# The last row group of a graph attention layer: x times the row sum in PSUM ahead of the projection, and a norm taken from the bank

## The chip, the cores and the metric

The kernel runs on the 8 cores of one Trainium2 chip, each on 512 of the 4096 rows and without talk between the cores. The metric is the device time of the slowest core in microseconds (us), the median of several runs.

## The reference, cut to what matters

One attention layer over a graph, a residual and a layer norm without weights:

```python
q = x @ Wq.T + bq;  k = key @ Wk.T + bk;  v = value @ Wv.T + bv
scores = q @ k.T / sqrt(4096)
s = scores * adj
s = where(abs(s) < 1e-5, -1e9, s)
prob = softmax(s, axis=-1)
z = x + (prob @ v) @ Wm.T + bm
out = (z - mean(z)) / sqrt(var(z) + 1e-5)       # over the 512 columns
```

All tensors are float32; x, key and value are 4096 x 512, adj is 4096 x 4096, the weights are 512 x 512.

## The kernel before

Each core holds its 512 rows as four groups of 128 (G = 4), the 512 features as four chunks of 128 (C = 4). Every float32 matmul is made of three on split operands: a rounded high part and the remaining low part (`times`, lines 250 to 256: high x high, high x low, low x high). ACT rounds the high parts, DVE subtracts to get the low ones.

The program is written out by hand, engine by engine, in one block per engine; the order of the code is the order on the engine, and semaphores carry all dependences (`wait_ge`, `then_inc`). SP issues nearly all loads and stores. The stages:

1. Queries, then queries times Wk (`qp`), so that the keys need no projection.
2. Scores, 32 tiles of 128 keys by 512 rows. PE adds them on top of a bias row that ACT has copied into the PSUM banks ahead (`seed`, semaphore `seeded`; these matmuls have no start flag). DVE multiplies by adj, ACT takes the magnitude, DVE masks and tracks the maximum.
3. Wv and Wm are multiplied into one matrix (`wvm`), so that the value projection and the output projection are one.
4. DVE subtracts the maximum, ACT takes exp, the result is split, and PE adds up 32 tiles of value times p into banks 0 to 3 (`O_BANKS`): the unnormalized output, transposed. DVE adds up p into `sums`; POOL's all-reduce makes row sums of it; DVE takes its own rows' part out (line 711), reduces it to 128x4 (line 714) and inverts it (`rinv`, line 716).
5. The end. ACT rounds the four chunks of the output (`o_h`, line 477), DVE subtracts (`o_l`, line 516). PE projects group after group (line 364 and on) in five parts, `OUT_PARTS`: groups 0, 1 and 2 whole into banks 7, 4 and 6, group 3 in two halves of 256 columns into banks 5 and 0. Ahead of that `y` holds x plus the bias row. For every part DVE makes y = bank x rinv + y (`residual`, line 726) and its statistics (`statistics`, line 733), and for every group the mean and variance (`moments`, line 737). The statistics have one extra triple whose last value is epsilon x 512, so the aggregate gives variance plus epsilon. POOL raises it to the power -0.5 (line 503). Groups 0 to 2 are scaled by ACT (line 481) with a shift that POOL computes (line 506) and stored by SP (line 243). Group 3 is scaled by DVE alone, both halves one after the other (line 753); SP stores the first half (line 245), ACT the second (line 484).

Of the kernel before, what the change touches and what calls it, by code (L numbers as in the profile page):

```python
# [16 lines left out]
ALU = mybir.AluOpType  # L17
ACT = mybir.ActivationFunctionType
AX = mybir.AxisListType
# [8 lines left out]
D = 512  # L28
ROWS = N // CORES
G = ROWS // P  # L30
C = D // P
# [14 lines left out]
EPS = 1e-5  # L46
# [20 lines left out]
WHOLE, HALVES = slice(0, D), (slice(0, D // 2), slice(D // 2, D))  # L67
OUT_PARTS = [(0, WHOLE, 7), (1, WHOLE, 4), (2, WHOLE, 6), (3, HALVES[0], 5), (3, HALVES[1], 0)]
STATS, EPS_TUPLE = 6, 3
STAT_WIDTH = 2 * STATS + EPS_TUPLE  # L70
EPS_AT = (STATS, STATS, STATS, 2 * STATS)


# [4 lines left out]
def gnn_attention(nc, xw, x, adj, Wk, Wv, WmT, keyT, value, biases, bm, ident_in, out):  # L78
# [5 lines left out]
    with ExitStack() as ctx:  # L84
        def sb(name, shape, dt=F32, where=ctx):
            return where.enter_context(nc.sbuf_tensor(name, [P] + shape, dt))

        def sem(name):
            return ctx.enter_context(nc.semaphore(name))

        bank = ctx.enter_context(nc.psum_tensor("bank", [P, BANKS, W], F32))
# [4 lines left out]
        bias_c = sb("bias_c", [3, C])  # L96
        bk_scaled, bq_bk = sb("bk_scaled", [C]), sb("bq_bk", [C])
        bq_bk_sum = sb("bq_bk_sum", [1])
        rinv = sb("rinv", [G])
        stats, mean_var = sb("stats", [G, STAT_WIDTH]), sb("mean_var", [G, 2])  # L100
        minus_half, rs, shift = (sb(n, [G]) for n in ("minus_half", "rs", "shift"))

# [14 lines left out]
        wvm_h, wvm_l = sb("wvm_h", [C, D], F32R), sb("wvm_l", [C, D], F32R)  # L117
# [16 lines left out]
        y = sb("y", [G, D])  # L134
# [29 lines left out]
        wvm_done, wvm_hi, wvm_lo = sem("wvm_done"), sem("wvm_hi"), sem("wvm_lo")  # L164
        vb_part = sem("vb_part")
        vb_spread, xb_done = sem("vb_spread"), sem("xb_done")
# [3 lines left out]
        summed, row_sums, rinv_done = sem("summed"), sem("row_sums"), sem("rinv_done")  # L170
        own_sums = sem("own_sums")
        o_done, o_hi, o_lo = sem("o_done"), sem("o_hi"), sem("o_lo")

        projected, y_done, stats_done = sem("projected"), sem("y_done"), sem("stats_done")
        var_ready, half_set, eps_set = sem("var_ready"), sem("half_set"), sem("eps_set")
        root_done, shift_ready = sem("root_done"), sem("shift_ready")
        scaled, normed = sem("scaled"), sem("normed")

        block = ctx.enter_context(nc.Block())

# [69 lines left out]
        def _(pe):  # L250
            def times(dst, a, b, start, stop):

                (ah, al), (bh, bl) = a, b
                pe.matmul(dst, ah, bh, start=start, stop=False, skip_group_check=True)  # L254
                pe.matmul(dst, ah, bl, start=False, stop=False, skip_group_check=True)  # L255
                return pe.matmul(dst, al, bh, start=False, stop=stop, skip_group_check=True)  # L256

            def cols(k):
                return slice(k * P, (k + 1) * P)
# [102 lines left out]


            for k, (g, out_cols, to) in enumerate(OUT_PARTS):
                for d in range(C):
                    if k == 0:
                        pe.wait_ge(o_lo, d + 1)
                    mm = times(bank[:, to, out_cols], (o_h[:, d, cols(g)], o_l[:, d, cols(g)]),
                               (wvm_h[:, d, out_cols], wvm_l[:, d, out_cols]), d == 0, d == C - 1)
                mm.then_inc(projected, 1)  # L370

        @block.scalar
        def _(act):
# [101 lines left out]
            for d in range(C):  # L475
                act.wait_ge(o_done, d + 1)
                act.activation(o_h[:, d], bank[:, O_BANKS[d]], ACT.Copy).then_inc(o_hi, 1)

            for g in range(G - 1):
                act.wait_ge(shift_ready, g + 1)  # L480
                act.activation(y[:, g], y[:, g], ACT.Identity, bias=shift[:, g:g + 1],
                               scale=rs[:, g:g + 1]).then_inc(normed, 1)
            act.wait_ge(scaled, 2)
            act.dma_start(out_t[:, G - 1, HALVES[1]], y[:, G - 1, HALVES[1]]).then_inc(last_stored, 16)
            act.wait_ge(last_stored, 16)

# [23 lines left out]
        def _(dve):  # L510
# [168 lines left out]
            for w in range(1, len(VALUE_UNITS)):  # L679
# [14 lines left out]
                if X_UNIT <= w < X_UNIT + G:  # L694

                    g = w - X_UNIT
# [4 lines left out]

            dve.memset(stats[:], 0.0).then_inc(eps_set, 1)
            dve.wait_ge(eps_set, 1)
            for g in range(G):
                dve.memset(stats[:, g, EPS_AT[g] + EPS_TUPLE - 1:EPS_AT[g] + EPS_TUPLE], EPS * D).then_inc(eps_set, 1)
            dve.wait_ge(summed, len(VALUE_UNITS) - 2)
            dve.tensor_tensor(sums[:, 0], sums[:, 0], sums[:, 1], ALU.add).then_inc(summed, 1)
# [2 lines left out]
            row_sum_g = row_sum.rearrange("p (g k) -> p g k", k=P)  # L710
            dve.tensor_tensor(row_sum_g, row_sum_g, ident[:].unsqueeze(1).broadcast_to([P, G, P]),
                              ALU.mult).then_inc(own_sums, 1)
            dve.wait_ge(own_sums, 1)
            dve.tensor_reduce(rinv[:], row_sum_g, AX.X, ALU.add).then_inc(own_sums, 1)
            dve.wait_ge(own_sums, 2)
            dve.reciprocal(rinv[:], rinv[:]).then_inc(rinv_done, 1)
            for d in range(C):
                dve.wait_ge(o_hi, d + 1)
                minus_hi(o_l[:, d], bank[:, O_BANKS[d]], o_h[:, d]).then_inc(o_lo, 1)
# [2 lines left out]
            def residual(k):  # L722

                g, c, src = OUT_PARTS[k]
                dve.wait_ge(projected, k + 1)
                dve.scalar_tensor_tensor(y[:, g, c], bank[:, src, c], rinv[:, g:g + 1], y[:, g, c], ALU.mult,  # L726
                                         ALU.add).then_inc(y_done, 1)

            def statistics(k):
                g, c, _ = OUT_PARTS[k]  # L730
                first = (k - g) * STATS
                dve.wait_ge(y_done, k + 1)
                dve.bn_stats(stats[:, g, first:first + STATS], y[:, g, c]).then_inc(stats_done, 1)  # L733

            def moments(g, parts_done):
                dve.wait_ge(stats_done, parts_done)
                dve.bn_aggr(mean_var[:, g], stats[:, g, 0:EPS_AT[g] + EPS_TUPLE]).then_inc(var_ready, 1)

# [3 lines left out]
            for g in range(G - 1):  # L742
                residual(g)
                statistics(g)
                moments(g, g + 1)
            residual(G - 1)
            statistics(G - 1)
            residual(G)
            statistics(G)
            moments(G - 1, G + 1)  # L750
            dve.wait_ge(root_done, G)
            for half in HALVES:
                dve.tensor_scalar(y[:, G - 1, half], y[:, G - 1, half], mean_var[:, G - 1, 0:1], rs[:, G - 1:G],
                                  ALU.subtract, ALU.mult).then_inc(scaled, 1)


# [40 lines left out]
```

## Time and profile before

| | us |
|---|---|
| median of 3 runs (231.79, 232.0, 265.08) | 232.0 |
| the profiled execution | 231.32 |
| its span on the slowest core, core 0 | 229.5 |
| spans of the eight cores | 228.8 to 229.5 |
| PE busy on core 0 | 223.6 |
| DVE, ACT, POOL busy | 193.8, 117.4, 20.4 |

The span runs from the first to the last instruction of a core; the execution's own time is 1.8 us longer. Times of the trace count from the span's start. An engine name with a q (SPq, ACTq) is its queue issuing a transfer. A busy PE is not PE at its peak, and matmuls overlap: one of 512 columns lasts 0.39 us in the list, while the next starts 0.23 us later.

### The profile page before, as it was taken

How to read it: one execution, taken by the hardware profiler on the slowest of the kernel's cores; microseconds unless marked ns; L12 is line 12 of the kernel's file. 1: busy time of each engine (PE TensorE's matmuls, PEld its weight loads, DVE VectorE, ACT ScalarE, POOL GpSimd, SP SyncE). 2: the span in 40 equal slices, each digit the busy share in tenths (PEclk: the TensorE clock that was granted, in tenths of full speed). 3: DMA queues.
4: the chain of work that ended last, by engine and by line, in shares of the span. 5: the costliest groups of instructions: out<-in, count | busy, mean ns of one | idle time of the engine just before them, and what ended most of it. 6: DMA issues, size and time to landing. Idle time of an engine off the chain costs nothing.

```text
span 229.5 us, 2551 instructions; the slowest of 8 cores (228.8 to 229.5 us)
## 1 busy us (share of the span) xinstructions
PE 223.6 (97%) x996; PEld 186.2 (81%) x996; DVE 193.8 (84%) x211; ACT 117.4 (51%) x131; POOL 20.4 (9%) x16
## 2 busy tenths in 40 slices
PE   8999999999999999999999999999999999999991
PEld 8888888888888888888888888888888888888880
DVE  3589989796199999998899999999999999843763
ACT  3267887553167657743415765655555565311221
POOL 0003200000000000000013007500000000005031
PEclk9999999999999999999999999999999999999999
DMA  6899994006999597692502952504160000000022
GB/s 138 287 322 328 327 287 154 4 0 178 300 304 330 198 298 202 211 289 81 174 0 66 240 160 86 167 16 149 47 173 0 0 3 0 0 0 0 3 77 106
DMA packets 10429, 32.74 MB, mean 143 GB/s; under 512 B 817, under 2 KB 1201, under 8 KB 8370
## 3 DMA queue, kind: packets, MB, share of 16 engines
q1 hardware_dynamic: 10274, 32.45, 46.2%
q8 instruction: 8, 0.13, 0.2%
q10 hardware_dynamic: 144, 0.13, 0.2%
q14 instruction: 3, 0.02, 0.0%
HBM read 31.53 MB, written 1.05 MB: 142 GB/s over the span
## 4 chain that ended last, share of the span: by engine, by line
PE 96%; DVE 1%; issue 1%; POOL 0%; POOLq 0%; DVEq 0%
PE bank L256 30%; PE bank L254 30%; PE bank L255 30%; PE bank L267 2%; PE bank L275 1%; PE bank L279 1%; PE bank L283 1%; PE bank L264 1%; PE bank L347 0%; PE bank L340 0%; PE bank L343 0%; DVE y L726 0%; DVE stats L733 0%; POOLq L84 0%; POOL rs L503 0%
## 5 line engine op out<-in xcount | busy, mean ns | idle before, releaser
L254 PE MATMUL bank<-qp_h,hi 128*128 128x512 f32 x128 | 49.8, 389 | 0.0
L255 PE MATMUL bank<-qp_l,hi 128*128 128x512 f32 x128 | 49.8, 389 | 0.0
L256 PE MATMUL bank<-qp_h,lo 128*128 128x512 f32 x128 | 49.8, 389 | 0.0
L254 PE MATMUL bank<-p_h,hi 128*128 128x512 f32 x124 | 48.2, 389 | 0.0
L255 PE MATMUL bank<-p_l,hi 128*128 128x512 f32 x124 | 48.2, 389 | 0.0
L256 PE MATMUL bank<-p_h,lo 128*128 128x512 f32 x124 | 48.2, 389 | 0.0
L516 DVE TENSOR_TENSOR lo<-raw,hi 128x1024 fp32r<-128x1024 f32 x34 | 42.0, 1244 | 0.1
L381 ACT ACTIVATE hi<-raw 128x1024 fp32r<-128x1024 f32 x34 | 35.4, 1047 | 7.8 <-DMA raw<-keyT_in 7.8
L454 ACT ACTIVATE p_h<-t_s 128x1024 fp32r<-128x1024 f32 (+1 forms) x17 | 17.2, 1010 | 32.7 <-PE bank L256 32.6
L438 ACT ACTIVATE mag<-t_s 128x1024 f32<-128x1024 f32 (+1 forms) x17 | 17.2, 1012 | 32.6 <-DVE t_s L585 32.6
L585 DVE TENSOR_TENSOR t_s<-bank,adj_s 128x1024 f32<-128x1024 f32 (+1 forms) x17 | 19.7, 1161 | 10.7 <-DMA adj_s<-adj_in 6.8
L255 PEld LDWEIGHTS bank<-qp_l,hi 128*128 128x128 f32 x128 | 24.0, 188 | 5.0
L256 PEld LDWEIGHTS bank<-qp_h,lo 128*128 128x128 f32 x128 | 24.0, 188 | 5.0
L254 PEld LDWEIGHTS bank<-qp_h,hi 128*128 128x128 f32 x128 | 24.0, 188 | 4.9
L255 PEld LDWEIGHTS bank<-p_l,hi 128*128 128x128 f32 x124 | 23.3, 188 | 4.9
L256 PEld LDWEIGHTS bank<-p_h,lo 128*128 128x128 f32 x124 | 23.3, 188 | 4.9
L254 PEld LDWEIGHTS bank<-p_h,hi 128*128 128x128 f32 x124 | 23.3, 188 | 4.8
L516 DVE TENSOR_TENSOR p_l<-t_s,p_h 128x1024 fp32r<-128x1024 f32 (+1 forms) x17 | 21.6, 1270 | 5.5 <-ACT p_h L454 5.3
L445 ACT ACTIVATE t_s<-t_s 128x1024 f32<-128x1024 f32 (+1 forms) x17 | 16.9, 994 | 6.5 <-DVE t_s L651 6.5
L591 DVE SCALAR_TENSOR_TENSOR t_s<-mag,t_s 128x1024 f32<-128x1024 f32 (+1 forms) x17 | 19.7, 1160 | 0.0
L651 DVE TENSOR_TENSOR t_s<-t_s,mag 128x1024 f32<-128x1024 f32 (+1 forms) x17 | 19.5, 1154 | 0.0
L603 DVE TENSOR_TENSOR maxima<-maxima,t_s 128x1024 f32<-128x1024 f32 (+1 forms) x15 | 17.3, 1151 | 0.1
(96 smaller groups left out, 250.3 us busy)
## 6 DMA issues: line engine op xcount, KB each, us to landing
raw<-keyT_in SPq DMA_DIRECT2D x8, 1024.0 KB, 11.0
adj_s<-adj_in SPq DMA_DIRECT2D x8, 1024.0 KB, 8.9
raw<-value_in SPq DMA_DIRECT2D x8, 1024.0 KB, 7.0
xw_s<-xw_in SPq DMA_DIRECT2D x3, 512.0 KB, 8.1
wk_s<-Wk_in SPq DMA_DIRECT2D x4, 256.0 KB, 9.6
raw<-WmT_in SPq DMA_DIRECT2D x1, 1024.0 KB, 17.1
raw<-Wv_in SPq DMA_DIRECT2D x1, 1024.0 KB, 9.4
y<-x_in SPq DMA_DIRECT2D x1, 1024.0 KB, 8.0
```

The lines of the kernel that those rows point to most:

```text
L254: pe.matmul(dst, ah, bh, start=start, stop=False, skip_group_check=True)
L255: pe.matmul(dst, ah, bl, start=False, stop=False, skip_group_check=True)
L256: return pe.matmul(dst, al, bh, start=False, stop=stop, skip_group_check=True)
L381: act.activation(parts(item)[0][:, two], raw[k][:, two], ACT.Copy).then_inc(piece_hi, 1)
L438: act.activation(mag[:, i % MAGS, 0:count], t_s[:, kt:kt + count], ACT.Abs).then_inc(mag_done, 1)
L445: act.activation(t_s[:, kt:kt + count], t_s[:, kt:kt + count], ACT.Exp, scale=MASK).then_inc(exp_done, 1)
L454: act.activation(p_h[:, ring], t_s[:, kt:kt + count], ACT.Copy).then_inc(ph_done, 1)
L516: return dve.tensor_tensor(lo_part, whole, hi_part.bitcast(F32), ALU.subtract)
L585: dve.tensor_tensor(t_s[:, kt:kt + count], bank[:, first:first + count], adj_s[:, b % ADJ_SLOTS, piece:piece + count], ALU.mult).then_inc( ...
L591: dve.scalar_tensor_tensor(t_s[:, kt:kt + count], mag[:, i % MAGS, 0:count], CUT, t_s[:, kt:kt + count], ALU.is_lt, ALU.subtract, reverse1 ...
L603: dve.tensor_tensor(maxima[:, half], so_far, t_s[:, kt:kt + count], ALU.max).then_inc(max_part, 1)
L651: dve.tensor_tensor(t_s[:, kt:kt + count], t_s[:, kt:kt + count], top, ALU.subtract).then_inc(shifted, 1)
```

## The change

For group 3 (the parts from `SEEDED_PART` = 3 on) the residual is made in PSUM. The layer norm of z is the same as that of z times the row sum r, if epsilon is multiplied by r squared. So:

- DVE keeps the row sums themselves in a new tile `rsum` beside their inverse; one instruction of 128x1 puts epsilon x 512 x r x r into group 3's statistics in place of a constant.
- ACT writes y x r (x plus bias times the row sum) into the two halves' banks, behind its o_h copies. PE waits for that (`out_seeded`) ahead of each half, and its projection has no start flag there, so that it adds on top.
- DVE takes the statistics of both halves from the banks; the two residual instructions of group 3 are gone.
- At the end DVE first centres the second half (bank less mean, into y) without waiting for the root, then scales the first half from its bank once the root is there; ACT scales the centred second half and stores it.

The tile `rsum` of 16 bytes per partition stands ahead of the large tiles in SBUF, and tiles are placed in steps of 32 bytes, so every tile behind it begins 32 bytes further on.

```diff
--- before.py
+++ after.py
@@ -68,6 +68,7 @@
 OUT_PARTS = [(0, WHOLE, 7), (1, WHOLE, 4), (2, WHOLE, 6), (3, HALVES[0], 5), (3, HALVES[1], 0)]
 STATS, EPS_TUPLE = 6, 3
 STAT_WIDTH = 2 * STATS + EPS_TUPLE
+SEEDED_PART = 3
 EPS_AT = (STATS, STATS, STATS, 2 * STATS)
 
 
@@ -96,7 +97,7 @@
         bias_c = sb("bias_c", [3, C])
         bk_scaled, bq_bk = sb("bk_scaled", [C]), sb("bq_bk", [C])
         bq_bk_sum = sb("bq_bk_sum", [1])
-        rinv = sb("rinv", [G])
+        rsum, rinv = sb("rsum", [G]), sb("rinv", [G])
         stats, mean_var = sb("stats", [G, STAT_WIDTH]), sb("mean_var", [G, 2])
         minus_half, rs, shift = (sb(n, [G]) for n in ("minus_half", "rs", "shift"))
 
@@ -171,10 +172,11 @@
         own_sums = sem("own_sums")
         o_done, o_hi, o_lo = sem("o_done"), sem("o_hi"), sem("o_lo")
 
+        out_seeded = sem("out_seeded")
         projected, y_done, stats_done = sem("projected"), sem("y_done"), sem("stats_done")
         var_ready, half_set, eps_set = sem("var_ready"), sem("half_set"), sem("eps_set")
         root_done, shift_ready = sem("root_done"), sem("shift_ready")
-        scaled, normed = sem("scaled"), sem("normed")
+        centred, scaled, last_scaled, normed = sem("centred"), sem("scaled"), sem("last_scaled"), sem("normed")
 
         block = ctx.enter_context(nc.Block())
 
@@ -362,11 +364,14 @@
 
 
             for k, (g, out_cols, to) in enumerate(OUT_PARTS):
+                if k >= SEEDED_PART:
+                    pe.wait_ge(out_seeded, k - SEEDED_PART + 1)
                 for d in range(C):
                     if k == 0:
                         pe.wait_ge(o_lo, d + 1)
                     mm = times(bank[:, to, out_cols], (o_h[:, d, cols(g)], o_l[:, d, cols(g)]),
-                               (wvm_h[:, d, out_cols], wvm_l[:, d, out_cols]), d == 0, d == C - 1)
+                               (wvm_h[:, d, out_cols], wvm_l[:, d, out_cols]), d == 0 and k < SEEDED_PART,
+                               d == C - 1)
                 mm.then_inc(projected, 1)
 
         @block.scalar
@@ -476,11 +481,24 @@
                 act.wait_ge(o_done, d + 1)
                 act.activation(o_h[:, d], bank[:, O_BANKS[d]], ACT.Copy).then_inc(o_hi, 1)
 
+            act.wait_ge(own_sums, 2)
+            act.wait_ge(xb_done, G)
+            act.wait_ge(wvm_lo, C)
+            act.wait_ge(o_lo, 1)
+            for k in range(SEEDED_PART, len(OUT_PARTS)):
+
+                g, c, to = OUT_PARTS[k]
+                act.activation(bank[:, to, c], y[:, g, c], ACT.Copy, scale=rsum[:, g:g + 1]).then_inc(out_seeded, 1)
+
             for g in range(G - 1):
                 act.wait_ge(shift_ready, g + 1)
                 act.activation(y[:, g], y[:, g], ACT.Identity, bias=shift[:, g:g + 1],
                                scale=rs[:, g:g + 1]).then_inc(normed, 1)
-            act.wait_ge(scaled, 2)
+            act.wait_ge(centred, 1)
+            act.wait_ge(root_done, G)
+            act.activation(y[:, G - 1, HALVES[1]], y[:, G - 1, HALVES[1]], ACT.Copy,
+                           scale=rs[:, G - 1:G]).then_inc(last_scaled, 1)
+            act.wait_ge(last_scaled, 1)
             act.dma_start(out_t[:, G - 1, HALVES[1]], y[:, G - 1, HALVES[1]]).then_inc(last_stored, 16)
             act.wait_ge(last_stored, 16)
 
@@ -701,7 +719,7 @@
 
             dve.memset(stats[:], 0.0).then_inc(eps_set, 1)
             dve.wait_ge(eps_set, 1)
-            for g in range(G):
+            for g in range(G - 1):
                 dve.memset(stats[:, g, EPS_AT[g] + EPS_TUPLE - 1:EPS_AT[g] + EPS_TUPLE], EPS * D).then_inc(eps_set, 1)
             dve.wait_ge(summed, len(VALUE_UNITS) - 2)
             dve.tensor_tensor(sums[:, 0], sums[:, 0], sums[:, 1], ALU.add).then_inc(summed, 1)
@@ -711,9 +729,13 @@
             dve.tensor_tensor(row_sum_g, row_sum_g, ident[:].unsqueeze(1).broadcast_to([P, G, P]),
                               ALU.mult).then_inc(own_sums, 1)
             dve.wait_ge(own_sums, 1)
-            dve.tensor_reduce(rinv[:], row_sum_g, AX.X, ALU.add).then_inc(own_sums, 1)
+            dve.tensor_reduce(rsum[:], row_sum_g, AX.X, ALU.add).then_inc(own_sums, 1)
             dve.wait_ge(own_sums, 2)
-            dve.reciprocal(rinv[:], rinv[:]).then_inc(rinv_done, 1)
+            dve.reciprocal(rinv[:], rsum[:]).then_inc(rinv_done, 1)
+
+            dve.scalar_tensor_tensor(stats[:, G - 1, EPS_AT[G - 1] + EPS_TUPLE - 1:EPS_AT[G - 1] + EPS_TUPLE],
+                                     rsum[:, G - 1:G], EPS * D, rsum[:, G - 1:G], ALU.mult,
+                                     ALU.mult).then_inc(eps_set, 1)
             for d in range(C):
                 dve.wait_ge(o_hi, d + 1)
                 minus_hi(o_l[:, d], bank[:, O_BANKS[d]], o_h[:, d]).then_inc(o_lo, 1)
@@ -727,10 +749,14 @@
                                          ALU.add).then_inc(y_done, 1)
 
             def statistics(k):
-                g, c, _ = OUT_PARTS[k]
+                g, c, src = OUT_PARTS[k]
                 first = (k - g) * STATS
-                dve.wait_ge(y_done, k + 1)
-                dve.bn_stats(stats[:, g, first:first + STATS], y[:, g, c]).then_inc(stats_done, 1)
+                if k < SEEDED_PART:
+                    dve.wait_ge(y_done, k + 1)
+                    dve.bn_stats(stats[:, g, first:first + STATS], y[:, g, c]).then_inc(stats_done, 1)
+                else:
+                    dve.wait_ge(projected, k + 1)
+                    dve.bn_stats(stats[:, g, first:first + STATS], bank[:, src, c]).then_inc(stats_done, 1)
 
             def moments(g, parts_done):
                 dve.wait_ge(stats_done, parts_done)
@@ -743,15 +769,16 @@
                 residual(g)
                 statistics(g)
                 moments(g, g + 1)
-            residual(G - 1)
             statistics(G - 1)
-            residual(G)
             statistics(G)
             moments(G - 1, G + 1)
+            dve.wait_ge(var_ready, G)
+            (_, _, src_0), (_, _, src_1) = OUT_PARTS[SEEDED_PART:]
+            dve.tensor_scalar(y[:, G - 1, HALVES[1]], bank[:, src_1, HALVES[1]], mean_var[:, G - 1, 0:1], None,
+                              ALU.subtract).then_inc(centred, 1)
             dve.wait_ge(root_done, G)
-            for half in HALVES:
-                dve.tensor_scalar(y[:, G - 1, half], y[:, G - 1, half], mean_var[:, G - 1, 0:1], rs[:, G - 1:G],
-                                  ALU.subtract, ALU.mult).then_inc(scaled, 1)
+            dve.tensor_scalar(y[:, G - 1, HALVES[0]], bank[:, src_0, HALVES[0]], mean_var[:, G - 1, 0:1],
+                              rs[:, G - 1:G], ALU.subtract, ALU.mult).then_inc(scaled, 1)
 
 
 def kernel(x, adj, L0_gnn_key, L0_gnn_value, L0_gnn_Wq, L0_gnn_bq, L0_gnn_Wk, L0_gnn_bk,
```

DVE at the end of the program, before, from the statistics of the third group on (BN_AGGR makes mean and variance; `y<-bank,rinv,y` is the residual):

```order
L733 BN_STATS stats<-y 128x6 [waits y_done]
L737 BN_AGGR mean_var<-stats 128x2 [waits stats_done]
L726 SCALAR_TENSOR_TENSOR y<-bank,rinv,y 128x256 [waits projected]
L733 BN_STATS stats<-y 128x6 [waits y_done]
L726 SCALAR_TENSOR_TENSOR y<-bank,rinv,y 128x256 [waits projected]
L733 BN_STATS stats<-y 128x6 [waits y_done]
L737 BN_AGGR mean_var<-stats 128x2 [waits stats_done]
L753 TENSOR_SCALAR y<-y,mean_var,rs 128x256 [waits root_done]
L753 TENSOR_SCALAR y<-y,mean_var,rs 128x256
```

The same place of DVE in the changed program:

```order
L756 BN_STATS stats<-y 128x6 [waits y_done]
L763 BN_AGGR mean_var<-stats 128x2 [waits stats_done]
L759 BN_STATS stats<-bank 128x6 [waits projected] x2
L763 BN_AGGR mean_var<-stats 128x2 [waits stats_done]
L777 TENSOR_SCALAR y<-bank,mean_var 128x256 [waits var_ready]
L780 TENSOR_SCALAR y<-bank,mean_var,rs 128x256 [waits root_done]
```

Two instructions are gone from between the projection and the aggregate, and only one of the two at the end still waits for the root.

ACT from the last exponentials' split to its end, before (the DMA is the store of the second half):

```order
L454 ACTIVATE p_h<-t_s 128x1024 [waits pv_done,exp_done]
L445 ACTIVATE t_s<-t_s 128x1024 [waits shifted]
L454 ACTIVATE p_h<-t_s 128x1024 [waits pv_done,exp_done]
L477 ACTIVATE o_h<-bank 128x512 [waits o_done] x4
L481 ACTIVATE y<-y,shift,rs 128x512 [waits shift_ready] x3
L484 DMA out_rows<-y 128x256 [waits scaled]
```

The same place of ACT in the changed program:

```order
L459 ACTIVATE p_h<-t_s 128x1024 [waits pv_done,exp_done]
L482 ACTIVATE o_h<-bank 128x512 [waits o_done] x4
L491 ACTIVATE bank<-y,rsum 128x256 [waits wvm_lo,o_lo,xb_done,own_sums]
L491 ACTIVATE bank<-y,rsum 128x256
L495 ACTIVATE y<-y,shift,rs 128x512 [waits shift_ready] x3
L499 ACTIVATE y<-y,rs 128x256 [waits root_done,centred]
L502 DMA out_rows<-y 128x256 [waits last_scaled]
```

The two seeds (`bank<-y,rsum`) stand between the o_h copies and the three normalizations, and the store now waits for ACT's own scaling instead of DVE's.

## Rows read from the trace of the kernel before

**Rows 1.** The page, part 1: busy us, share of the span, instructions.
```profile
PE 223.6 (97%) x996; PEld 186.2 (81%) x996; DVE 193.8 (84%) x211; ACT 117.4 (51%) x131; POOL 20.4 (9%) x16
```

**Rows 2.** The chain of waits, last microseconds: start us, us, what.
```profile
224.24 1.41 issue
```

**Rows 3.** Timeline, 224 us on: start us, us, engine, line, tiles [idle before].
```profile
224.09 0.28 PE L256 MATMUL bank<-wvm_h,o_l 128*128 128x256 f32 x1
224.28 0.81 ACT L481 ACTIVATE y<-y,shift,rs 128x512 f32<-128x512 f32 x1 [1.90 <-POOL shift L506]
224.41 0.48 DVE L726 SCALAR_TENSOR_TENSOR y<-bank,rinv,y 128x256 f32<-128x256 f32 x1 [0.34 <-PE bank L256]
224.92 0.43 DVE L733 BATCH_NORM_STATS2 stats<-y 128x6 f32<-128x256 f32 x1
...
225.39 0.22 DVE L737 BATCH_NORM_AGGREGATE mean_var<-stats 128x2 f32<-128x15 f32 x1
225.69 0.55 POOL L503 TENSOR_TENSOR rs<-mean_var,minus_half 128x1 f32<-128x1 f32 x1 [1.45 <-DVE mean_var L737]
226.28 0.74 DVE L753 TENSOR_SCALAR y<-y,mean_var,rs 128x256 f32<-128x256 f32 x2 [0.67 <-POOL rs L503]
226.72 0.33 SPq L245 DMA_DIRECT2D out_rows<-y  x1
227.05 0.37 ACTq L484 DMA_DIRECT2D out_rows<-y  x1
```

**Rows 4.** Stretches: us, busy PE PEld DVE ACT POOL, PEclk, DMA share, GB/s.
```profile
226.70:227.50 0.80, 0.00 (x0) 0.00 (x0) 0.31 (x1) 0.00 (x0) 0.00 (x0) 1.00 0.00 0
227.50:228.40 0.90, 0.00 (x0) 0.00 (x0) 0.00 (x0) 0.00 (x0) 0.00 (x0) 1.00 0.87 290
```

**Rows 5.** DMA issues of the stores: KB each, median us to landing.
```profile
out_rows<-y SPq DMA_DIRECT2D x3, 256.0 KB, 2.0
...
out_rows<-y ACTq DMA_DIRECT2D x1, 128.0 KB, 2.0
```

**Rows 6.** Timeline from the end of the value matmuls.
```profile
211.33 2.64 ACT L477 ACTIVATE o_h<-bank 128x512 fp32r<-128x512 f32 x4 [7.72 <-PE bank L256]
...
211.64 0.18 DVE L716 RECIPROCAL rinv<-rinv 128x4 f32<-128x4 f32 x1
...
211.96 2.73 DVE L516 TENSOR_TENSOR o_l<-bank,o_h 128x512 fp32r<-128x512 f32 x4
...
213.17 0.39 PE L254 MATMUL bank<-wvm_h,o_h 128*128 128x512 f32 x1
...
221.33 0.28 PE L254 MATMUL bank<-wvm_h,o_h 128*128 128x256 f32 x1
```

**Rows 7.** Groups by line and shape, DVE then ACT: busy us, mean ns, idle.
```profile
L726 DVE SCALAR_TENSOR_TENSOR y<-bank,rinv,y 128x512 f32<-128x512 f32 x3 | 2.3, 751 | 3.4 <-PE bank L256 3.4
...
L551 DVE TENSOR_SCALAR q_bk<-bank,bk_scaled,bq_bk_sum 128x512 f32<-128x512 f32 x1 | 0.8, 802 | 0.0
L753 DVE TENSOR_SCALAR y<-y,mean_var,rs 128x256 f32<-128x256 f32 x2 | 0.7, 412 | 0.7 <-POOL rs L503 0.7
...
L609 DVE TENSOR_SCALAR vb<-raw,bias_c 128x512 f32<-128x512 f32 x1 | 0.5, 482 | 0.0
...
L381 ACT ACTIVATE hi<-raw 128x1024 fp32r<-128x1024 f32 x34 | 35.4, 1047 | 7.8 <-DMA raw<-keyT_in 7.8
...
L409 ACT ACTIVATE q_h<-bank,bias_c 128x512 fp32r<-128x512 f32 x4 | 2.7, 690 | 0.2 <-PE bank L256 0.2
...
L405 ACT ACTIVATE wk_h<-wk_s 128x512 fp32r<-128x512 f32 x4 | 2.4, 627 | 1.6 <-DMA wk_s<-Wk_in 1.6
```

**Rows 8.** Timeline, third group: DVE and POOL side by side.
```profile
223.16 0.44 DVE L726 SCALAR_TENSOR_TENSOR y<-bank,rinv,y 128x256 f32<-128x256 f32 x1
...
223.33 0.55 POOL L503 TENSOR_TENSOR rs<-mean_var,minus_half 128x1 f32<-128x1 f32 x1 [1.80 <-DVE mean_var L737]
```

**Rows 9.** A stretch of the loads, columns as in rows 4.
```profile
10.00:20.00 10.00, 10.00 (x45) 8.25 (x45) 8.81 (x17) 6.99 (x11) 0.00 (x0) 1.00 0.98 322
```

## The prediction

> **What bounds the kernel now.** I read the page's engine line first [rows 1]. PE is busy for 223.6 of the 229.5 us span, so nearly all of it, and its last matmul ends at 224.09 + 0.28 = 224.37 [rows 3]. The change touches only what follows the first projections. So the question is how long the kernel needs from 224.37 to its end, 5.1 us, and who waits for whom in that stretch.
>
> The chain of waits is the second view, and has to be read with care: where the last microseconds are at stake it shows "issue 1.41" [rows 2], because it followed POOL's queue back into the third row group. The timeline [rows 3] gives the real order: the residual of the last half at 224.41 (it waited 0.34 for PE), statistics 224.92, aggregate 225.39, POOL's power 225.69, DVE's two scalings from 226.28 on (0.74 together), SP's store at 226.72, ACT's at 227.05. From there the third view takes over, the DMA share by stretches [rows 4]: for 0.8 us nothing moves, then for 0.9 us the engines are at 87%. Those 0.9 us are both stores together, 2 x 128 KB at 290 GB/s. Issued 0.33 us apart, they do not move side by side for free but share a path that is nearly full. **What sets the end is the first issue plus the time for both**, not the last issue; after the data 1.1 us remain to the end of the span.
>
> **The change, part by part.** All times are on the clock of the profiled execution.
>
> *PE's waits and the seeds.* ACT now writes two 128x256 seeds behind its four o_h copies, which end at 211.33 + 2.64 = 213.97 [rows 6]. Its other conditions are met by then (the row sums are reduced before the reciprocal at 211.64). A seed costs at most the 0.81 of a full-width normalization [rows 3], so both are there by 215.6. PE comes to the first seeded half at 221.33 [rows 6], 5.7 us later, and ACT's next work needs a projected group anyway. Cost nothing; without that cover it would be PE's time one for one. Two more matmuls that carry a wait on a semaphore long set cost nothing either: the score matmuls wait for ACT's seeds in the same way, and PE is busy throughout [rows 1].
>
> *The new 128x1 DVE instruction* (scaled epsilon) stands between the reciprocal and o_l. Its price lies between nothing and the 0.18 of the 128x4 reciprocal [rows 6]. The reciprocal ends at 211.82 and o_l starts at 211.96, when o_h is there, so o_l slips by 0.04 or so at most. The first of the four o_l ends at 211.96 + 0.68 = 212.64, and PE begins the projection at 213.17 [rows 6]: 0.5 us of cover. Nothing. (One 128x1 memset less, at 206, lay under the value matmuls.)
>
> *The residual of the first half goes.* DVE then only waits longer for PE, whose end stays. Nothing.
>
> *The residual of the last half goes*: 0.48 and the 0.03 to the next instruction [rows 3]. This is on the path: the statistics start at 224.41 and not at 224.92, a gain of 0.51. They now read the bank. Price between 0.43 (the same operation out of SBUF) and 0.48 (the residual of this width out of the bank) [rows 3]. I take 0.43, since the operation stays the same.
>
> *Aggregate and power* are unchanged: statistics to 224.84, aggregate 224.88 to 225.10, 0.08 to POOL, power 225.18 to 225.73, 0.04 to those who wait: **225.77**, against 226.28.
>
> *Centring the second half* lies beside the power, from 225.14. Price: from 0.41 (the scaling of this width out of SBUF) to 0.80 (a full-width tensor_scalar out of the bank) [rows 7]. I take 0.46, the mean of the two half-width residuals out of the bank (0.44 and 0.48, [rows 3, 8]), so it ends at 225.60 and is hidden. At 0.80 it would end at 225.94 and hold both scalings up by 0.2.
>
> *DVE's scaling of the first half* now reads the bank: again 0.41 to 0.80. I take 0.51, the 0.80 of the full width less the 0.29 between a residual's full width (0.75, [rows 7]) and its half (0.46). It ends at 226.28, and SP's store follows 0.03 later: **226.31** (before 226.72).
>
> The rows hint at a difference between the two memories: at full width 482 ns out of SBUF against 802 ns out of the bank [rows 7], though the second also has one operand more. The Trainium skill, page "VectorE: DVE Perf Modes", section "Why PSUM operands drop a tier", says that an fp32 tensor_scalar runs at double rate out of SBUF only, since PSUM gives VectorE one read port; this speaks against the edit. By this rule the scaling gets slower, as I took it; without it 0.41 would hold and SP's store would stand at 226.21.
>
> *ACT's scaling of the second half*, from 225.77. For half the width I take off 0.21, half of what separates its 1024-column copies from 512 columns (1047 - 627 ns, [rows 7]). Price: 0.42 (a copy of 627 less 0.21) to 0.60 (the normalization's 0.81 with two operands). I take 0.48, from the 690 ns with one per-partition operand. ACT is free by then: its third normalization ends at 225.09 [rows 3]. The end is 226.25, ACT's store stands at **226.28** (before 227.05).
>
> *The stores.* ACT's comes 0.77 earlier, SP's 0.41. But the first byte follows the first issue by 0.8, and both take 0.9. The first issue goes from 226.72 to 226.28, so the data ends 0.44 earlier, and what follows it moves along. The third group's store, issued when ACT is done at 225.09, lands 2.0 later [rows 5], at 227.1, before the data of the last two begins: no new collision.
>
> **Sum:** 0.51 from the residual, less 0.07 because the first store now waits for a slower scaling: 0.44 us. The profiled execution took 231.32, so it would take 230.88. The two runs shown that lie together are 231.79 and 232.0 (the third, 265.08, lies far off and I leave it out), on average 231.9, 0.6 above the profiled one; the median given is 232.0. On 231.9 the gain gives **231.5**. Its own range: a gain of 0.2 (centring at its upper price) to 0.51 (scaling at 0.41), on bases from 231.32 to 232.0: 230.8 to 231.8.
>
> **The rivals.**
>
> 1. *Forecast*, a gain of about 0.44, 231.5: chance 0.72.
>
> 2. *The stores' path is not the limit; the last issue sets the end.* Then 227.05 to 226.31 counts in full, 0.74: 231.2. For it: 128 KB land as late after the issue as 256 KB, 2.0 us [rows 5], as if size did not matter. Against it: the 87% of [rows 4]. Chance 0.10.
>
> 3. *The power waits for the centring.* If POOL and DVE stand in each other's way, the power starts after 225.60 instead of 225.18. That takes 0.45 and leaves nothing: 231.9. Against it: in the third group the power began at 223.33 while DVE's residual ran (223.16 to 223.60) and took the same 0.55 as the last one, which had DVE idle [rows 3, 8]. For it: the instruction that now overlaps is another one. Chance 0.11.
>
> 4. *Slower: the loads.* The new tile stands ahead of the large ones, so each of these begins 32 bytes further on. If transfers to the new addresses take longer, it is felt at the start, where the DMA engines are at 98% from 10 to 20 us [rows 9]. Each per cent there is 0.1 us if PE has no margin. At 4.4% the gain is used up; at 8% the kernel takes 0.8 - 0.44 = 0.36 longer: 232.3. For it: the engines have no room there. Against it: PE is at 10.00 of those 10 us, without a sign that it waits for data [rows 9]. Chance 0.07.
>
> **How the numbers follow.** The predicted time is the forecast's 231.5. The range goes down to rival 2 on a low base (231.32 - 0.74 = 230.6, of which I keep 230.7) and up past rival 3 to the edge of rival 4, 232.2. Outside stay most of rival 4 and a little of rival 2. Two per cent, about what a measurement of this kernel can tell from no change, is 4.6 us, nearly the whole tail behind PE; no case comes near it. Faster by more 0.01, within 0.97, slower by more 0.02.
>
> **What the profile after would show.** Right: the last statistics start 0.04 behind PE's end and read the bank for 0.43 to 0.48; from PE's end to the power's start it is 0.8, not 1.3; DVE's last scaling takes about 0.51 and ACT's about 0.48, side by side; the two stores are issued within 0.1 us of each other; their data is one stretch of 0.8 to 0.9 us that starts 0.8 after the first issue. Wrong: a gap in PE ahead of a seeded half; a power that starts only when the centring has ended; a scaling from the bank of 0.41; data of the stores that ends 0.75 earlier; a last matmul of PE more than 0.3 from 224.37.

## The result

The changed kernel takes 231.23 us (median of 20 runs), the kernel before 231.77 on the same occasion (19 runs): a ratio of 0.9975, 95% interval 0.9963 to 0.9987, so 0.3 to 0.9 us faster. A second comparison on one chip gave 231.28 against 231.73, ratio 0.9974 (0.9959 to 0.9989). The forecast was 231.5 and a gain of 0.44. Within the 2% that the prediction used as its bound this is "no change"; with this many runs it is a clear small gain. The 265 us of one early run is a disturbed run; such runs are left out of all medians and ratios here and below.

The profiled execution of the changed kernel took 231.18, only 0.14 less than that of before (231.32, which is less than any of the 20 runs of before). A pair of traces can't show this gain in its totals: a core's span scatters from run to run with a standard deviation of 0.35 us, and the time follows the slowest of eight. What can be compared is the distance from the start of PE's last matmul. Its end of the program, as the timeline of the changed kernel has it (start us, us, engine, line, tiles):

```profile
224.23 0.28 PE L258 MATMUL bank<-wvm_h,o_l 128*128 128x256 f32 x1
224.42 0.81 ACT L495 ACTIVATE y<-y,shift,rs 128x512 f32<-128x512 f32 x1 [1.90 <-POOL shift L524]
224.55 0.43 DVE L759 BATCH_NORM_STATS2 stats<-bank 128x6 f32<-128x256 f32 x1 [0.85 <-PE bank L258]
225.01 0.22 DVE L763 BATCH_NORM_AGGREGATE mean_var<-stats 128x2 f32<-128x15 f32 x1
225.27 0.48 DVE L777 TENSOR_SCALAR y<-bank,mean_var 128x256 f32<-128x256 f32 x1
225.32 0.55 POOL L521 TENSOR_TENSOR rs<-mean_var,minus_half 128x1 f32<-128x1 f32 x1 [0.94 <-DVE mean_var L763]
225.90 0.55 DVE L780 TENSOR_SCALAR y<-bank,mean_var,rs 128x256 f32<-128x256 f32 x1
225.96 0.51 ACT L499 ACTIVATE y<-y,rs 128x256 f32<-128x256 f32 x1 [0.73 <-POOL rs L521]
226.47 0.33 SPq L247 DMA_DIRECT2D out_rows<-y  x1
226.50 0.38 ACTq L502 DMA_DIRECT2D out_rows<-y  x1
```

Against [rows 3]: the residual is gone and the statistics start 0.32 behind the last matmul's start, as the residual did; the power starts at 1.09 and not 1.60; the two scalings run side by side; the stores are issued at 2.24 and 2.27, where they stood at 2.63 and 2.96. All eight cores agree on these distances within 0.02 in either trace. Then the stretches (us, busy PE PEld DVE ACT POOL, PEclk, DMA share, GB/s), same core:

```profile
226.90:227.25 0.35, 0.00 (x0) 0.00 (x0) 0.00 (x0) 0.00 (x0) 0.00 (x0) 1.00 0.00 0
227.25:228.20 0.95, 0.00 (x0) 0.00 (x0) 0.00 (x0) 0.00 (x0) 0.00 (x0) 1.00 0.83 276
```

One stretch of 0.9, as in [rows 4], that begins 0.8 behind the first issue. In stretches of 0.05 us the data (the end of the last stretch in which the DMA engines are busy for a tenth or more) ends 3.94 to 4.00 behind the last matmul's start on the eight cores; before it was 4.33 to 4.38. **The stores' data ends 0.39 earlier**: that is the gain, and the rest of the measured 0.45 to 0.54 lies within the scatter.

The seeds and the new small instruction cost nothing, as the same timeline shows near 212 us:

```profile
211.78 0.18 DVE L734 RECIPROCAL rinv<-rsum 128x4 f32<-128x4 f32 x1
211.87 0.13 DVE L736 SCALAR_TENSOR_TENSOR stats<-rsum 128x1 f32<-128x1 f32 x1
212.11 2.74 DVE L534 TENSOR_TENSOR o_l<-bank,o_h 128x512 fp32r<-128x512 f32 x4
214.01 0.87 ACT L491 ACTIVATE bank<-y,rsum 128x256 f32<-128x256 f32 x2
```

The first o_l starts 0.63 behind the first o_h, as in [rows 6], the seeds are there at 214.88, and PE goes from the last whole group to the first seeded half (221.48) without a gap.

### The profile page after: what moved, and what is told of

Same layout as the page of the kernel before. It is cut to its first block, busy times and chain, and to the rows that moved or that the text cites. A ratio compares the mean times of both kernels' runs of the same rounds, so it can differ in the third digit from the quotient of the medians.

```text
span 229.5 us, 2555 instructions; the slowest of 8 cores (228.7 to 229.5 us)
## 1 busy us (share of the span) xinstructions
PE 223.7 (97%) x996; PEld 186.2 (81%) x996; DVE 192.9 (84%) x209; ACT 118.6 (52%) x134; POOL 20.4 (9%) x16
## 3 DMA queue, kind: packets, MB, share of 16 engines
HBM read 31.53 MB, written 1.05 MB: 142 GB/s over the span
## 4 chain that ended last, share of the span: by engine, by line
PE 96%; DVE 1%; issue 1%; POOL 0%; POOLq 0%; ACT 0%; ACTq 0%
PE bank L258 30%; PE bank L257 30%; PE bank L256 30%; PE bank L269 2%; PE bank L277 1%; PE bank L281 1%; PE bank L285 1%; PE bank L266 1%; PE bank L349 0%; PE bank L345 0%; PE bank L342 0%; DVE y L748 0%; DVE stats L756 0%; POOLq L85 0%; POOL rs L521 0%
```

## The experiments

Two theories were to be told apart first. Mine: the stores share one full path, so the end follows the first issue plus the time for all bytes. The rival: the last issue sets the end, so that scaling on two engines is worth its full 0.4. Behind that: does reading from the bank (PSUM), and not from SBUF, make the scaling slower, and does the centring get in POOL's way? Medians of 11 or 12 runs each; the four from the change to old_places ran on one chip (before: 231.73), the last four on another (before: 231.72), and each is compared with its own runs of before. Distances are counted from the start of PE's last matmul, on all eight cores.

| kernel | first store's issue | other store's | data ends | median us | less than before |
|---|---|---|---|---|---|
| before | 2.63 (SP) | 2.96 | 4.33 to 4.38 | 231.73 | |
| the change, again | 2.24 (SP) | 2.27 | 3.94 to 3.99 | 231.28 | 0.45 |
| two_engines | 2.79 (SP) | 2.95 | 4.49 to 4.54 | 231.99 | -0.26 |
| seeds_only | 2.24 (SP) | 2.70 | 4.05 to 4.10 | 231.38 | 0.35 |
| old_places | 2.24 (SP) | 2.27 | 3.94 to 3.99 | 231.19 | 0.54 |
| one_store | 2.25 (SP) | none | 3.54 to 3.60 | 230.82 | 0.90 |
| out_of_sbuf | 2.11 (SP) | 2.27 | 3.84 to 3.89 (packets) | 231.17 | 0.55 |
| centre_sbuf | 2.41 (SP) | 2.43 | 4.15 to 4.20 (packets) | 231.54 | 0.19 |
| whole_store | 2.31 (SP) | none | 3.91 to 3.97 | 231.17 | 0.55 |

(In out_of_sbuf and centre_sbuf a packet of 8 KB of instructions moves on every core while the stores end, or just after. For these two the column gives the end of the stores' own last packets; in the changed kernel those end at 3.97 to 4.02.) The ratios' intervals are wider than these medians suggest: 1.0006 (0.9991 to 1.0021) for two_engines, 0.9985 (0.9967 to 1.0003) for seeds_only, 0.9961 (0.9937 to 0.9984) for old_places, 0.9969 (0.9946 to 0.9993) for one_store, and 0.9996, 0.9994 and 0.9991, each about 0.002 either way, for the last three. So the times alone show a gain for the change, old_places and one_store, and nothing for the others. The verdicts below rest on the distances.

**The change again** (`again`), unaltered.

> The changed kernel as it is, for comparison on one chip with the next three. If the change is worth what 20 runs said, 0.4 to 0.7 us faster than before. From the start of PE's last matmul: SP's store issued at 2.25, ACT's at 2.27 (before 2.63 and 2.96), end of the stores' data at 3.95 (before 4.35). From there to the end of the span 1.2, against 0.95 before, if two stores that finish together close later; about the same 1.0 in both if the difference in the first pair of traces was chance.

As expected up to the data. From there to the end of the span it took 1.16 on the average of the cores against 0.95 before, so the span keeps only half of the gain; but the execution's own time exceeds the slowest core's span by 1.69 now and by 1.87 before (11 and 32 runs). Together 2.85 and 2.82: what follows the data costs the same, only split otherwise. Why it is split otherwise is open.

**The second part alone** (`two_engines`): the kernel before, with (in this and the next cuts of code, dots mark what is left out)

```diff
-            act.wait_ge(scaled, 2)
+            act.wait_ge(centred, 1)
+            act.wait_ge(root_done, G)
+            act.activation(y[:, G - 1, HALVES[1]], y[:, G - 1, HALVES[1]], ACT.Copy,
+                           scale=rs[:, G - 1:G]).then_inc(last_scaled, 1)
+            act.wait_ge(last_scaled, 1)
...
+            dve.wait_ge(var_ready, G)
+            dve.tensor_scalar(y[:, G - 1, HALVES[1]], y[:, G - 1, HALVES[1]], mean_var[:, G - 1, 0:1], None,
+                              ALU.subtract).then_inc(centred, 1)
             dve.wait_ge(root_done, G)
-            for half in HALVES:
-                dve.tensor_scalar(y[:, G - 1, half], ...
+            dve.tensor_scalar(y[:, G - 1, HALVES[0]], ...
```

> The kernel before with the second part of the change alone: DVE centres the second half, ACT scales it, no seeds, residuals and statistics as before. Theory (the stores share one full path, the first issue sets the end of the data): SP's store stays 2.63 behind the start of PE's last matmul, ACT's comes forward from 2.96 to about 2.8, the data ends at 4.33 to 4.38 as before, time unchanged within 0.1 us. Rival (the last issue sets the end): data 0.16 earlier, 4.2. Rival (stores that finish together close later): data unchanged and the end 0.1 to 0.25 later, so slower than before by that. Another rival: the centring, now out of SBUF, gets in the way of POOL's power, which then lasts longer than 0.55.

Slower by the medians, its data later on all eight cores, and by none of the first two theories but by the last rival. Its timeline:

```profile
226.53 0.35 DVE L756 TENSOR_SCALAR y<-y,mean_var 128x256 f32<-128x256 f32 x1
226.58 0.71 POOL L507 TENSOR_TENSOR rs<-mean_var,minus_half 128x1 f32<-128x1 f32 x1 [1.46 <-DVE mean_var L741]
227.32 0.41 DVE L759 TENSOR_SCALAR y<-y,mean_var,rs 128x256 f32<-128x256 f32 x1 [0.44 <-POOL rs L507]
227.38 0.51 ACT L485 ACTIVATE y<-y,rs 128x256 f32<-128x256 f32 x1 [1.41 <-POOL rs L507]
```

The power takes 0.71 where it takes 0.55 in [rows 3] and in the changed kernel. The 0.16 goes on to SP's store (2.79 for 2.63) and to the data (4.49 for 4.33), although ACT's store is not later. So the first issue sets the end here too.

**The first part alone** (`seeds_only`): the changed kernel, with

```diff
-            act.wait_ge(centred, 1)
-            act.wait_ge(root_done, G)
-            act.activation(y[:, G - 1, HALVES[1]], ...).then_inc(last_scaled, 1)
-            act.wait_ge(last_scaled, 1)
+            act.wait_ge(scaled, 2)
...
-            dve.tensor_scalar(y[:, G - 1, HALVES[1]], bank[:, src_1, HALVES[1]], ...).then_inc(centred, 1)
             dve.wait_ge(root_done, G)
-            dve.tensor_scalar(y[:, G - 1, HALVES[0]], bank[:, src_0, HALVES[0]], ...
+            for _, half, src in OUT_PARTS[SEEDED_PART:]:
+                dve.tensor_scalar(y[:, G - 1, half], bank[:, src, half], mean_var[:, G - 1, 0:1], rs[:, G - 1:G],
+                                  ALU.subtract, ALU.mult).then_inc(scaled, 1)
```

> The changed kernel without its second part: seeds, statistics from the banks, but DVE scales both halves one after the other out of the banks and ACT only issues the second store. Theory (first issue and full path): SP's store at 2.25 as in the changed kernel, ACT's about 0.48 later (2.73 against 2.27), the data ends at 3.95 to 4.05, so at most 0.1 later than in the changed kernel. Rival (the last issue sets the end): 0.46 later, 4.4. If stores that finish together close later, the closing falls from 1.2 back to 0.95 and this kernel is 0.1 to 0.2 us faster than the changed one.

The two issues on core 7, where PE's last matmul starts at 224.22:

```profile
226.47 0.33 SPq L247 DMA_DIRECT2D out_rows<-y  x1
226.92 0.37 ACTq L498 DMA_DIRECT2D out_rows<-y  x1
```

The stretch of the same core that holds the data:

```profile
227.20:228.35 1.15, 0.00 (x0) 0.00 (x0) 0.00 (x0) 0.00 (x0) 0.00 (x0) 0.50 0.69 228
```

ACT's store is 0.43 later than in the changed kernel, the data only 0.1, and the medians differ by 0.10. The rival of the last issue is out. The second part of the change is worth 0.1 us of data on top of the first, the first part the rest. The third theory, that stores which finish together close later, is not borne out: from the data to the span's end it is 1.05 here against 1.16, and the time is higher, not lower.

**The old addresses** (`old_places`): the changed kernel, with

```diff
-        rsum, rinv = sb("rsum", [G]), sb("rinv", [G])
+        rsum, rinv = ratio[:, 0:G], sb("rinv", [G])
...
```

> The changed kernel with the row sums kept in the first four columns of the tile ratio, which is dead by then, so that every large tile begins where it did before the change. Theory: nothing, within 0.2 us of the changed kernel, PE's last matmul at the same 224.0 on the average of the cores. Rival (tiles 32 bytes further on make transfers or operands slower): PE's last matmul 0.2 us earlier (223.86 was the average before, 224.05 after, in one trace each) and the time 0.2 us or more lower.

Within 0.1 of the changed kernel. PE's last matmul starts at 224.03 on the average of the cores, at 224.04 in `again`: the 32 bytes cost nothing that shows.

**One store left out** (`one_store`): the changed kernel, with

```diff
-            act.dma_start(out_t[:, G - 1, HALVES[1]], y[:, G - 1, HALVES[1]]).then_inc(last_stored, 16)
-            act.wait_ge(last_stored, 16)
...
-            sp.wait_ge(last_stored, 16)
+            sp.wait_ge(last_scaled, 1)
```

> The changed kernel without the store of the last group's second half; those 128 x 256 values of each core are left out of the output. All else is computed. Theory (the two stores share one full path): SP's store stays at 2.25 behind the start of PE's last matmul, its data takes about 0.45 in place of 0.9 and ends at 3.5 in place of 3.95, and the kernel is 0.4 to 0.45 us faster than the changed one. Rival (a store's end hangs on its issue alone, size and company do not matter): within 0.1 us of the changed kernel.

The stretches of core 0, whose store is issued at 226.40:

```profile
227.20:227.70 0.50, 0.00 (x0) 0.00 (x0) 0.00 (x0) 0.00 (x0) 0.00 (x0) 0.50 0.78 260
```

Half the bytes take 0.5 to 0.6 in place of 0.9 to 0.95, and the time falls by 0.46 against `again` (0.45 if each is counted from its own runs of before). The first byte comes as long after the first issue as with both stores, so what the second store adds is 0.4 of data and no wait of its own: the theory's direct measurement.

**Out of SBUF** (`out_of_sbuf`): the changed kernel, with a copy on the idle ACT ahead of its third normalization, and DVE's scaling from y:

```diff
+                if g == G - 2:
+                    act.wait_ge(out_seeded, 1)
+                    act.wait_ge(stats_done, G)
+                    act.activation(y[:, G - 1, HALVES[0]], bank[:, OUT_PARTS[SEEDED_PART][2], HALVES[0]],
+                                   ACT.Copy).then_inc(half_out, 1)
...
-            dve.tensor_scalar(y[:, G - 1, HALVES[0]], bank[:, src_0, HALVES[0]], mean_var[:, G - 1, 0:1],
+            dve.wait_ge(half_out, 1)
+            dve.tensor_scalar(y[:, G - 1, HALVES[0]], y[:, G - 1, HALVES[0]], mean_var[:, G - 1, 0:1],
```

> The changed kernel, but ACT, idle there, copies the last group's first half from its bank into y ahead of its third normalization, and DVE's last scaling reads it from there. Theory (the bank costs the scaling 0.13: 0.54 in the changed kernel against 0.41 out of SBUF before): scaling 0.41, SP's store at 2.12 and not 2.25, ACT's unchanged at 2.27, data 0.1 to 0.13 earlier, 3.83 to 3.85, time about 0.1 us lower than the changed kernel. Rival (not the bank but the neighbourhood of ACT's scaling makes it long): 0.54 and no gain.

```profile
223.72 0.38 ACT L497 ACTIVATE y<-bank 128x256 f32<-128x256 f32 x1 [1.27 <-DVE stats L764]
...
225.25 0.55 POOL L526 TENSOR_TENSOR rs<-mean_var,minus_half 128x1 f32<-128x1 f32 x1 [0.94 <-DVE mean_var L768]
225.83 0.41 DVE L786 TENSOR_SCALAR y<-y,mean_var,rs 128x256 f32<-128x256 f32 x1
```

The same operation on the same width takes 0.41 out of SBUF and 0.55 out of the bank; SP's store and the data come 0.13 earlier. By the medians, each counted from its own runs of before, the gain over the changed kernel is 0.10; the times alone do not show it, since the ratio's interval is far wider.

**The centring out of SBUF** (`centre_sbuf`): `out_of_sbuf` with the halves' roles exchanged, so that this is the line that matters (against the changed kernel):

```diff
-            dve.tensor_scalar(y[:, G - 1, HALVES[1]], bank[:, src_1, HALVES[1]], mean_var[:, G - 1, 0:1], None,
+            dve.wait_ge(half_out, 1)
+            dve.tensor_scalar(y[:, G - 1, HALVES[0]], y[:, G - 1, HALVES[0]], mean_var[:, G - 1, 0:1], None,
                               ALU.subtract).then_inc(centred, 1)
```

> As the kernel out_of_sbuf, but the halves change roles: DVE centres the first half, out of SBUF, beside POOL's power; ACT scales and stores it; DVE scales the second half out of its bank and SP stores that. The only difference to the changed kernel that matters: the centring reads SBUF. Theory (a centring out of SBUF gets in POOL's way, as in two_engines, one out of the bank does not): the power lasts about 0.7 and not 0.55, both stores and the data come 0.15 later, SP's at 2.4, data to 4.1, and the time is 0.15 above the changed kernel. Rival (in two_engines it was something else, the residual or the SBUF copy of the second half): power 0.55, stores as in the changed kernel.

```profile
225.45 0.35 DVE L783 TENSOR_SCALAR y<-y,mean_var 128x256 f32<-128x256 f32 x1
225.50 0.71 POOL L526 TENSOR_TENSOR rs<-mean_var,minus_half 128x1 f32<-128x1 f32 x1 [0.94 <-DVE mean_var L768]
```

The centring itself is 0.13 shorter than out of the bank (0.48), and the power beside it 0.16 longer. Since the power is on the path, the faster instruction moves the first store and the data 0.17 back; by the medians, each counted from its own runs of before, the kernel is 0.26 slower than the changed one. `out_of_sbuf` has the same copy by ACT and a centring out of the bank, and its power stays at 0.55, so the copy is not what lengthens it.

**One transfer for both halves** (`whole_store`): ACT's store is gone, and SP stores the last group in whole rows.

```diff
             sp.wait_ge(scaled, 1)
-            sp.dma_start(out_t[:, G - 1, HALVES[0]], y[:, G - 1, HALVES[0]]).then_inc(out_stored, 16)
+            sp.wait_ge(last_scaled, 1)
+            sp.dma_start(out_t[:, G - 1], y[:, G - 1]).then_inc(out_stored, 16)
...
```

> The changed kernel with the last group stored by SP in one transfer of 256 KB in whole rows of 2 KB, once both halves are scaled, in place of two transfers in rows of 1 KB. Theory (first issue plus the time for all the bytes): the store is issued at 2.30, 0.05 later than the first now; the third group's 256 KB took 0.75 to 0.8 where the two halves take 0.9; so the data ends at 3.85 to 3.95, within 0.1 us of the changed kernel. Rival (two queues are faster than one): data 0.2 or more later.

Issued 0.07 later, data end the same. The median is 0.11 below `again`; the shorter stretch from the data to the span's end (0.82 against 1.16) may have to do with it, and why was not tried. `out_of_sbuf` and `whole_store`, both complete kernels, have the lowest medians, 231.17 each, but old_places with 231.19 is as low, and no run shows a difference in time between the three and the changed kernel.

## Why the prediction was right, and where it was off

- *Gain on the path.* The residual's 0.51 came exactly: the power starts 0.51 earlier. The statistics out of the bank took the 0.43 that I chose; the upper end, 0.48, did not occur.
- *The stores.* The step on which the sum turned, first issue plus the time for both, held within about 0.1 in every kernel that stores both halves: the widest miss is `seeds_only`, where the second store, issued 0.46 behind the first, ends the data 0.1 later. ACT's store came forward by 0.69, and the end by 0.39. Rival 2 would have given 0.7; `seeds_only` and `one_store` exclude it.
- *Sizes.* I put the first store at 2.19 behind the last matmul's start (226.28 less 224.09) and thought it would be ACT's; it is SP's and stands at 2.24, with ACT's at 2.27. DVE's scaling takes 0.55, not 0.51, and ACT's starts 0.05 later than I assumed and takes 0.51, not 0.48. That makes a gain of 0.39 in place of 0.44. The centring took 0.48, not 0.46, and still ended 0.12 before the power.
- *What follows the data.* I let it move along unchanged. It did so only in sum (2.85 against 2.82 in `again`): the part inside the span grew by 0.21, the part outside fell by 0.18, which I did not foresee.
- *The bank's price.* I took it from two rows that differed in two things. `out_of_sbuf` separates them: 0.41 against 0.55, so nearly all of the longer scaling is the memory's. The Trainium skill, page "VectorE: DVE Perf Modes", section "Why PSUM operands drop a tier", says that a PSUM operand keeps VectorE from reading through two ports at once and caps fp32 at single rate. The trace agrees that the bank costs time, and nearly the same for both operations: 0.14 for the scaling and 0.13 for the centring (0.48 against 0.35).
- *Rival 3* was the closest miss. POOL and DVE do get in each other's way, but only where the centring reads SBUF: 0.71 against 0.55. In the changed kernel it reads the bank, and the power stays at 0.55. My argument against the rival (a residual beside the third power) was about an instruction that reads the bank, too, and so did not reach the case that `two_engines` then showed. The Trainium skill names the resource: page "GPSIMD Engine Reference", section "Specifications", says that GpSimd's SBUF interfaces are shared with VectorE and contended by its two-port modes or two SBUF inputs. The trace agrees for the first, if the centring out of SBUF runs in such a mode, as its 0.35 against 0.48 suggests; no run here tried the second.
- *Rival 4* fell with `old_places`.
- *The base.* 0.13 of the 0.27 between 231.5 and 231.23 is that the kernel before has a median of 231.77, not the 231.9 of its two first runs; the rest is rounding and the measured gain, 0.54 with its interval of 0.3 to 0.9.
- *Luck.* The range, 230.7 to 232.2, is more than three times as wide as the gain and holds even the case without one (231.9). That the time fell into it says little; the distances of the traces are what bears the account out.

## What to carry to other kernels

At a kernel's tail, count the stores by bytes: where the last transfers nearly fill their path, the first issue and the total size set the end, and a second engine that hurries the last issue buys little (here 0.1 for 0.43). An operand's memory decides twice: a bank makes a DVE scaling of this width slower by 0.13, but the faster read out of SBUF can lengthen a POOL instruction beside it by 0.16, which is worse when POOL is on the path. Gains of a few tenths are read as distances from one anchor on all cores, not as the difference of two profiled totals.

## What the runs showed of the hardware

- A POOL power of 128x1 takes 0.55 alone or beside a DVE tensor_scalar out of the bank, and 0.71 beside one out of SBUF that runs for 0.35.
- 128 x 512 values in two stores of 128 KB occupy their path for 0.9 to 1.0 when these are issued up to 0.33 apart and for 1.0 to 1.1 at 0.46 apart, in one store of 256 KB for 0.8 to 0.9, and half of them for 0.5 to 0.6 (from the first packet's start to the last one's end); the first byte follows the first issue by 0.77 to 0.84 in all of them.
- The time outside the slowest core's span differs between kernels, 1.69 to 1.98 us. In the kernel before, `again` and `two_engines` it is the longer the shorter the time from the last data to the span's end (0.95, 1.16 and 0.89), with a sum of 2.82 to 2.87; `whole_store`, with 0.82 inside and 1.80 outside, does not fit that.
